# Four residual graph layers on 32 graphs: a slot for each operation of the first and last graphs, and another order in the loop

## The edit

In the kernel before, the starts of all graphs lie one period of 40 slots apart, and an operation's slot is start + stage, in the opening, the loop and the closing alike. In the kernel after, the period is 160 slots; an operation's stage counts for the loop only, and each operation carries two lists more: its slots for the first graphs (those ahead of the loop) and its slots for the last graphs (those behind it). The operations themselves, their waits, tiles and buffers are the same; what differs is the order on each engine, in the opening, in the loop (by the new stages) and in the closing, and which operations the opening and the closing hold. The diff is shown up to the end of TensorE's part, with three operations of other engines behind it; all others are changed in the same way.

```diff
--- before.py
+++ after.py
@@ -12,10 +12,10 @@
 LN_EPS = 1e-5
 DEG_EPS = 1e-6
 RING = 4
-PERIOD = 40
+PERIOD = 160
 LOOP = (8, 24)
-OPENING = (0, 40, 80, 120, 160, 200, 240, 280)
-CLOSING = (960, 1000, 1040, 1080, 1120, 1160, 1200, 1240)
+OPENING = (-856, 2345)
+CLOSING = (-852, 6221)
 
 
 def resnorm_gnn_stack(nc, x, adj, w0, a0, w1, b1, w2, b2, w3, b3, wg, bg, wc, out):
@@ -147,33 +147,33 @@
         def steps(eng, step):
 
 
-            for s in range(-200, 700):
+            for s in range(*OPENING):
                 step("opening", s)
             with eng.Fori(LOOP[0] // RING, LOOP[1] // RING) as q:
                 for k in range(RING):
                     for s in range(PERIOD):
                         step((q, k), s)
-            for s in range(700, 1700):
+            for s in range(*CLOSING):
                 step("closing", s)
 
-        def start(g):
-
-
-            if g < len(OPENING):
-                return OPENING[g]
-            return CLOSING[g - G] if g >= G - len(CLOSING) else g * PERIOD
-
-        def due(when, s, stage):
+        def due(when, s, stage, early, late):
+
+
+
+
 
 
             lag, at = divmod(stage, PERIOD)
             if when == "opening":
-                for g in range(0, LOOP[0] - lag):
-                    if start(g) + stage == s:
+                assert len(early) == LOOP[0] - lag
+                for g, slot in enumerate(early):
+                    if slot == s:
                         yield g, g % RING, g // RING
             elif when == "closing":
-                for g in range(LOOP[1] - lag, G):
-                    if start(g) + stage == s:
+                assert len(late) == max(0, G - (LOOP[1] - lag))
+                for n, slot in enumerate(late):
+                    if slot == s:
+                        g = n + G - len(late)
                         yield g, g % RING, g // RING
             elif at == s:
                 q, k = when
@@ -227,7 +227,8 @@
             weight("wc", wc_raw[:], wc)
 
             def step(when, s):
-                for g, k, quad in due(when, s, -152):
+                for g, k, quad in due(when, s, -327, (-388, -174, 769, 978, 1122, 1129, 1131, 1232, 1537, 1590,
+                                      1828), (3779, 4060, 4114, 4304, 4491)):
                     if not again(g, 4):
                         continue
 
@@ -237,7 +238,8 @@
                     sp.wait_ge(res_ok[0], g - 3)
                     load(quad, k)
 
-                for g, k, quad in due(when, s, 140):
+                for g, k, quad in due(when, s, 838, (1292, 1624, 1848), (4039, 4063, 4118, 4183, 4498, 4512, 4905,
+                                      4972, 5042, 5333, 5546, 5654, 5768)):
                     sp.wait_ge(x4_ok, g + 1)
                     sp.dma_start(out_g[quad, k], x4[k][:]).then_inc(stored[k], 16)
 
@@ -291,51 +293,59 @@
                 mm.then_inc(done, 1)
 
             def step(when, s):
-                for g, k, quad in due(when, s, 28):
+                for g, k, quad in due(when, s, 15, (-192, -38, 92, 231, 330, 475, 607, 817), (3646, 4023, 4088, 4220,
+                                      4296, 4437, 4621, 4750)):
                     if again(g):
                         pe.wait_ge(gate_tanh, g)
                     pe.wait_ge(s_ok, g + 1)
                     spread(ps_s[:, 0, :], s_col[k], s_mm)
 
-                for g, k, quad in due(when, s, 37):
+                for g, k, quad in due(when, s, 52, (-856, -106, 46, 176, 232, 457, 575, 826), (3770, 3867, 3959,
+                                      4138, 4380, 4446, 4578, 4746)):
                     if again(g):
                         pe.wait_ge(adjT_ok, g)
                     pe.wait_ge(adj_loaded[k], 16 * quad + 16)
                     turn(ps_adj, adj_in[k], adjT_mm)
 
-                for g, k, quad in due(when, s, 42):
+                for g, k, quad in due(when, s, 84, (46, 178, 207, 385, 563, 735, 931, 1031), (3894, 4145, 4265, 4386,
+                                      4438, 4693, 4808, 4989)):
                     if again(g):
                         pe.wait_ge(res_ok[0], g)
                     pe.wait_ge(x_loaded[k], 16 * quad + 16)
                     pe.wait_ge(e_full, g + 1)
                     product_f32(ps_l0, x_in[k], eT[k % 2], ExT_mm)
 
-                for g, k, quad in due(when, s, 55):
+                for g, k, quad in due(when, s, 112, (177, 433, 842, 993, 1255, 1352, 1382, 2018), (4131, 4153, 4227,
+                                      4446, 4516, 4619, 4622, 5277)):
+                    if first(g):
+                        pe.wait_ge(w_in["wc"], 16)
+                        turn(ps_l3, wc_raw[:, :, 0:F], wc_turned)
+                        turn(ps_u, wc_raw[:, :, F:2 * F], wc_turned)
+
+                for g, k, quad in due(when, s, 121, (62, 192, 316, 496, 589, 776, 990, 1119), (3963, 4157, 4364,
+                                      4426, 4486, 4723, 4828, 5100)):
                     if first(g):
                         pe.wait_ge(w_lo["w0"], 1)
                     pe.wait_ge(ExT_lo, g + 1)
                     product(ps_l0, ExT, W0, l0_mm)
 
-                for g, k, quad in due(when, s, 73):
-                    if first(g):
-                        pe.wait_ge(w_in["wc"], 16)
-                        turn(ps_l3, wc_raw[:, :, 0:F], wc_turned)
-                        turn(ps_u, wc_raw[:, :, F:2 * F], wc_turned)
-
-                for g, k, quad in due(when, s, 75):
+                for g, k, quad in due(when, s, 200, (193, 252, 484, 628, 742, 931, 1090), (3819, 4070, 4304, 4436,
+                                      4609, 4650, 4815, 5042, 5246)):
                     if again(g):
                         pe.wait_ge(h1_full, g)
                     pe.wait_ge(x1_lo, g + 1)
                     pe.wait_ge(adj_lo, g + 1)
                     product(ps_a1, x1_parts, adjT[k], a1T_mm)
 
-                for g, k, quad in due(when, s, 81):
+                for g, k, quad in due(when, s, 227, (205, 360, 517, 712, 789, 980, 1219), (3871, 4105, 4337, 4460,
+                                      4623, 4699, 4836, 5068, 5282)):
                     if first(g):
                         pe.wait_ge(w_lo["w1"], 1)
                     pe.wait_ge(a1T_lo, g + 1)
                     product(ps_a1, W1, a1T, h1_mm)
 
-                for g, k, quad in due(when, s, 94):
+                for g, k, quad in due(when, s, 270, (240, 473, 565, 762, 964, 1029, 1357), (3961, 4174, 4410, 4530,
+                                      4696, 4805, 4960, 5115, 5299)):
                     if first(g):
                         pe.wait_ge(w_lo["w2"], 1)
                     if again(g):
@@ -343,34 +353,40 @@
                     pe.wait_ge(h1_lo, g + 1)
                     product(ps_l1, h1, W2, sup2_mm)
 
-                for g, k, quad in due(when, s, 98):
+                for g, k, quad in due(when, s, 301, (263, 485, 598, 799, 987, 1077, 1801), (3980, 4211, 4426, 4551,
+                                      4721, 4819, 5014, 5143, 5345)):
                     pe.wait_ge(sup2_lo, g + 1)
                     product(ps_l1, sup2, adjT[k], h2_mm)
 
-                for g, k, quad in due(when, s, 108):
+                for g, k, quad in due(when, s, 349, (371, 531, 669, 867, 1014, 1138), (3860, 4031, 4240, 4446, 4614,
+                                      4745, 4895, 5051, 5250, 5393)):
                     if first(g):
                         pe.wait_ge(w_lo["w3"], 1)
                     pe.wait_ge(h2_lo, g + 1)
                     product(ps_l1, h2, W3, sup3_mm)
 
-                for g, k, quad in due(when, s, 120):
+                for g, k, quad in due(when, s, 375, (449, 545, 738, 929, 1015, 1167), (3921, 4093, 4269, 4463, 4626,
+                                      4758, 4956, 5086, 5286, 5419)):
                     pe.wait_ge(sup3_lo, g + 1)
                     product(ps_l1, adjT[k], sup3, o3_mm)
 
-                for g, k, quad in due(when, s, 135):
+                for g, k, quad in due(when, s, 453, (508, 654, 809, 1015, 1090, 1567), (4016, 4195, 4381, 4561, 4749,
+                                      4843, 5047, 5171, 5368, 5437)):
                     if again(g):
                         pe.wait_ge(agg_scaled, g)
                     pe.wait_ge(msg_lo, g + 1)
                     pe.wait_ge(link_ok, g + 1)
                     product(ps_l2, msg, (linkT[k],), a2T_mm)
 
-                for g, k, quad in due(when, s, 140):
+                for g, k, quad in due(when, s, 484, (541, 731, 827, 1035, 1141), (3613, 4052, 4227, 4413, 4610, 4783,
+                                      4914, 5061, 5246, 5393, 5443)):
                     if first(g):
                         pe.wait_ge(w_lo["wg"], 1)
                     pe.wait_ge(a2T_lo, g + 1)
                     product(ps_l2, a2T, WG, agg_mm)
 
-                for g, k, quad in due(when, s, 161):
```

(131 more changed lines are left out.)

167 lines of the change are left out of this document (96 added, 71 removed).

## What the kernel has to compute

```python
def reference(x, adj, L0_gnn_w, L0_gnn_a, L1_gnn_W1, L1_gnn_b1, L1_gnn_W2, L1_gnn_b2, L1_gnn_W3, L1_gnn_b3, L2_gnn_W, L2_gnn_b, L3_gnn_W):
    # x, adj: (32, 256, 256) f32
    ...
    def _L0_gnn_ref(x, A_shape, w, a):
        ...
        y = x @ w
        s = y @ a
        A = s[..., :, None] + s[..., None, :]
        A = jnp.tanh(A / 8.0) * 8.0
        A = jnp.where(A >= 0, A, 0.1 * A)
        A = jnp.exp(A) * A_shape
        A = A / jnp.sum(A, axis=-1, keepdims=True)
        A = A * jnp.sum(A_shape, axis=-1, keepdims=True)
        out = A @ x @ w
        return out
    ...
    def _L1_gnn_ref(batch_graph, adj, W1, b1, W2, b2, W3, b3):
        ...
        def _gcn_layer(x, adj, W, b):
            support = jnp.einsum('bnf,fh->bnh', x, W)
            return jnp.einsum('bnm,bmh->bnh', adj, support) + b
        ...
        x = jax.nn.relu(_gcn_layer(batch_graph, adj, W1, b1))
        x = jax.nn.relu(_gcn_layer(x, adj, W2, b2))
        out = _gcn_layer(x, adj, W3, b3)
        return out
    ...
    def _L2_gnn_ref(inputs, adj, W, b):
        ...
        def _gcn_norm(adj):
            A = (adj != 0).astype(adj.dtype)
            eye = jnp.eye(A.shape[-1], dtype=A.dtype)
            A = jnp.maximum(A, eye)
            deg = A.sum(axis=-1)
            dinv = jnp.where(deg > 0, jax.lax.rsqrt(deg), 0.0)
            return dinv[..., :, None] * A * dinv[..., None, :]
        norm = _gcn_norm(adj)
        h = jnp.einsum('bnf,fo->bno', inputs, W)
        agg = jnp.einsum('bnm,bmo->bno', norm, h)
        return jnp.tanh(agg + b)
    ...
    def _L3_gnn_ref(x, adj, W):
        ...
        deg = jnp.sum(adj, axis=-1, keepdims=True)
        agg = jnp.einsum('bij,bjf->bif', adj, x) / jnp.maximum(deg, EPS)
        cat = jnp.concatenate([x, agg], axis=2)
        out = jnp.einsum('bnf,of->bno', cat, W)
        return jax.nn.relu(out)
    x = _layernorm(x + _L0_gnn_ref(x, adj, L0_gnn_w, L0_gnn_a), axis=-1)
    x = _layernorm(x + _L1_gnn_ref(x, adj, L1_gnn_W1, L1_gnn_b1, L1_gnn_W2, L1_gnn_b2, L1_gnn_W3, L1_gnn_b3), axis=-1)
    x = _layernorm(x + _L2_gnn_ref(x, adj, L2_gnn_W, L2_gnn_b), axis=-1)
    x = _layernorm(x + _L3_gnn_ref(x, adj, L3_gnn_W), axis=-1)
    return x
```

## Baseline

| | before |
|---|---|
| time, median of 3 (lowest to highest) | 699.79 us (698.71 to 702.24) |
| profiled execution: its own time, its span | 703.37 us, 701.6 us |
| TensorE matmuls busy | 657.9 us, 94%, 5081 matmuls |
| TensorE weight loads busy | 629.7 us, 90% |
| VectorE busy | 570.5 us, 81% |
| ScalarE busy | 531.0 us, 76% |
| GpSimd busy | 402.3 us, 57% |

### Its profile

How to read it: one execution, slowest core, us unless ns; L and a number is a source line. 1 busy time by engine, 2 the same in 40 slices (tenths; PEclk the granted TensorE clock), 3 DMA queues, 4 the chain that set the end, 5 groups by cost and what they waited for, 6 DMA issues and landing times. The chain is left out here.

```text
span 701.6 us, 15967 instructions
## 1 busy us (share of the span) xinstructions
PE 657.9 (94%) x5081; PEld 629.7 (90%) x5081; DVE 570.5 (81%) x1840; ACT 531.0 (76%) x1128; POOL 402.3 (57%) x714
## 2 busy tenths in 40 slices
PE   5688999999999999999999999999999999998854
PEld 4577999999999999999999999999999999998754
DVE  3477889988888889988888899888898899887542
ACT  3557788888888888888888888888888888887432
POOL 2435566665656666566666666656666666655321
PEclk9899999999999999999999999999999999999975
DMA  8101111001111111011111110011111100000000
GB/s 255 37 31 31 32 46 47 17 30 46 47 46 46 45 45 32 12 45 45 45 45 45 45 45 19 26 46 46 46 46 46 46 18 16 2 16 17 16 15 30
DMA packets 29059, 28.29 MB, mean 40 GB/s; under 512 B 2256, under 2 KB 28752, under 8 KB 29008
## 3 DMA queue, kind: packets, MB, share of 16 engines
q1 hardware_dynamic: 29008, 27.67, 12.5%
HBM read 19.27 MB, written 8.39 MB: 39 GB/s over the span
## 5 line engine op out<-in xcount | busy, mean ns | idle before, releaser
L411 ACT ACTIVATE x<-res,shift,rstd 128x256 f32<-128x256 f32 x256 | 139.5, 594 | 39.7 <-POOL shift L844 39.7
L619 DVE BATCH_NORM_STATS2 stats<-res 128x6 f32<-128x256 f32 x256 | 95.8, 416 | 1.6 <-POOL res L898 1.2
L842 POOL TENSOR_TENSOR rstd<-var_eps,minus_half 128x2 f32<-128x2 f32 x128 | 88.8, 694 | 0.1
L837 POOL TENSOR_TENSOR var_eps<-mean_var,eps 128x2 f32<-128x2 f32 x128 | 25.7, 201 | 104.2 <-DVE mean_var L626 104.2
L278 PE MATMUL ps_l<-w_hi,h_hi 128*128 128x256 f32 x256 | 75.9, 296 | 5.8 <-POOL h_lo L832 5.8
L832 POOL TENSOR_TENSOR adjT_lo<-adjT_full,adjT_hi 128x512 fp32r<-128x512 f32 x32 | 47.9, 1498 | 50.0 <-ACT adjT_hi L406 50.0
L278 PE MATMUL ps_l<-w_hi,h_lo 128*128 128x256 f32 x256 | 72.6, 284 | 0.0
L278 PE MATMUL ps_l<-w_lo,h_hi 128*128 128x256 f32 x256 | 72.5, 283 | 0.0
L898 POOL TENSOR_TENSOR res<-agg,x 128x512 f32<-128x512 f32 x32 | 41.3, 1291 | 51.9 <-ACT agg L572 51.9
L406 ACT ACTIVATE sup_hi<-ps_l 128x512 fp32r<-128x512 f32 x64 | 37.6, 588 | 36.2 <-PE ps_l L278 36.2
L289 PE MATMUL ps_l<-eT,x_in 128*128 128x256 f32 x256 | 62.4, 388 | 2.3 <-DVE eT L653 2.3
(11 more groups left out here) (141 smaller groups left out, 2785.2 us busy)
## 6 DMA issues: line engine op xcount, KB each, us to landing
x_in<-in_x_dram SPq DMA_DIRECT2D x32, 256.0 KB, 2.8
adj_in<-in_adj_dram SPq DMA_DIRECT2D x32, 256.0 KB, 3.1
out_dram<-x SPq DMA_DIRECT2D x32, 256.0 KB, 2.2
w_raw<-in_L_gnn_W_dram SPq DMA_DIRECT2D x3, 256.0 KB, 6.2
wc_raw<-in_L_gnn_W_dram SPq DMA_DIRECT2D x1, 512.0 KB, 7.7
w_raw<-in_L_gnn_w_dram SPq DMA_DIRECT2D x1, 256.0 KB, 2.7
b_rows<-in_L_gnn_b_dram SPq DMA_DIRECT2D x2, 128.0 KB, 5.3
bg_rows<-in_L_gnn_b_dram SPq DMA_DIRECT2D x2, 128.0 KB, 5.5
```

Source lines behind the costliest of these rows:

```text
L411: ins = act.activation(dst[:, rt, :], res[n][:, rt, :], ACT.Identity, bias=shift[n][:, rt:rt + 1], scale=rstd[n][:, rt:rt + 1])
L619: ins = dve.bn_stats(stats[n][:, rt, :], res[n][:, rt, :])
L842: pool.tensor_tensor(rstd[n][:], var_eps[n][:], minus_half2[:], ALU.pow).then_inc(rstd_ok[n], 1)
```

## A guess before measuring

The prediction took TensorE to bound the kernel in the middle, with losses at both ends. Head 6 us, tail 3.5 us and loop 0 summed to about 10 us, so 690 us, between 679 and 699.

## Measured

Faster: a run takes 1.2% less time than it did.

| | before | after |
|---|---|---|
| time, median of 4 runs each (lowest to highest) | 700.42 us (698.71 to 702.24) | 692.52 us (691.11 to 693.04) |
| ratio after / before, 95% interval | | 0.9884 (0.9853 to 0.9914) |
| profiled execution: span | 701.6 us | 689.3 us |
| TensorE matmuls busy | 657.9 us | 651.1 us |

The kernel became faster by 7.9 us. The profiled execution of before was one of its longer ones (703.37 us), so the two traces differ by 12.3 us, more than the medians do.

The account below looks back on a forecast made before the run.

Parts of the forecast that it names:

- head: Opening: 30 more matmuls ahead of the first graph's last product save 4 us, the clock 2 us; 6 us in all.
- tail: Closing: the last graph's first adjacency product starts 4.5 us earlier, its chain about as long; 3.5 us gained.
- loop: Middle of the kernel: dependent products sit about as far apart as before, so 0 us gained.
- Clock: Opening, 20 to 60 us: filled waits mean less time at the granted clock of 0.83 and 0.91; 2 us gained.
- the way to a slower kernel: Loop: one product per graph waits 1.44 us for a GpSimd remainder, 23 us over 16 rounds, 713 us; slower 0.09.

## Afterwards

### Why the time came out in the predicted range, with two terms of the sum wrong

The kernel went from 700.4 to 692.5 us (ratio 0.9884, 0.9853 to 0.9914). The prediction, 690 us from 679 to 699, was right in total. Its sum was a head of 6 us, a tail of 3.5 us and a loop of 0. Measured are a head of 10.3 us, a loop of 0, and a tail that lost 1.9 us behind the new opening and gained 1.6 us behind the old one, so about 0 with its sign open. That the sum came so close was in part luck: a head that was too small and a tail that was too large made up for each other.

**The main cause is the new order of the opening.** With the opening and the loop new and the closing in its old order the kernel took 690.7 us; with the loop alone new 701.0 us; with the loop and the closing new 699.4 us. So the opening is worth 10.3 us, the closing about 2 us at most either way, and the loop nothing that can be measured. In the traces, TensorE had issued 457 matmuls by 80 us instead of 372: 85 x 0.125 us = 10.6 us of work that no longer has to be done later, in a kernel whose TensorE is busy nearly without a break from there to about 600 us.

**Head: right in kind, too small.** The prediction counted that 30 more matmuls stand ahead of the first graph's last product, 4 us, and added 2 us for the clock; it held that the first graph's chain could hardly be shortened by an order. The count is right (419 instead of 389 start ahead of it in the traces, 15 dummies of either kernel included); that the chain stays as long failed. The first starts of ScalarE's copy z, of VectorE's remainder of it and of the first graph's last product, which needs both (the first number behind the durations, in us), before and then after:

```profile
L406 ACT ACTIVATE z_hi<-ps_l x32: 575/580/597, 76.4 to 689.5; 128x512 fp32r<-128x512 f32 x32
L613 DVE TENSOR_TENSOR z_lo<-ps_l,z_hi x32: 679/681/691, 77.9 to 690.1; 128x512 fp32r<-128x512 f32 x32
L278 PE MATMUL ps_l<-z_hi,adjT_hi x128: 277/281/415, 82.1 to 693.1; 128*128 128x256 f32 x128
```
```profile
L425 ACT ACTIVATE z_hi<-ps_l x32: 572/594/607, 72.9 to 677.5; 128x512 fp32r<-128x512 f32 x32
L661 DVE TENSOR_TENSOR z_lo<-ps_l,z_hi x32: 658/686/693, 74.4 to 678.1; 128x512 fp32r<-128x512 f32 x32
L280 PE MATMUL ps_l<-z_hi,adjT_hi x128: 277/281/384, 75.5 to 680.8; 128*128 128x256 f32 x128
```

The last product begins at 75.5 us instead of 82.1, although the first graph's first norm comes 2 us later (25.6 instead of 23.6 us). From the z copy to that product it is 2.6 us instead of 5.7. In the old kernel the remainder is done at 77.9 + 0.7 = 78.6 us, and the product starts 3.5 us later, behind other graphs' matmuls that stand ahead of it in TensorE's program; in the new one it is 75.5 - 75.1 = 0.4 us. An order can shorten a chain, by what the chain waits behind other graphs' work. A last product that comes 6.6 us earlier, and 30 x 0.125 = 3.75 us of more work ahead of it, make 10.4 us, which is the 10.6 us of the count at 80 us.

**The early work on later graphs is needed too.** With every operation of the fifth and later graphs held until the first graph's last products were through, the new kernel took 707.1 us, 14.6 us more and longer than the old kernel (700.4 us). The first graph's last product still began at 78.1 us there, 4.0 us earlier than in the old kernel, so 4.0 of the 6.6 us came from the order of the first four graphs among themselves. Only 38 matmuls, 4.7 us, no longer stood ahead of that product; the rest of the loss came behind it, where TensorE was busy for 14.3 of 20 us because the fifth graph had nothing ready. A count of what stands ahead of one product misses that. How much of the 14.6 us the hold itself makes, by bunching that work, stays open.

**Clock: the estimate of 2 us fits what was measured.** The prediction had put 2 us of the head down to a higher granted clock in filled waits. The old kernel with 84 dummy matmuls in its waits took 697.8 us against 700.3 (ratio 0.9955, 0.9934 to 0.9975), 2.5 us less. The first graph's product with the first layer's weights, in the old kernel and then in the one with the dummies:

```profile
17.35 0.41 PE L278 MATMUL ps_l<-w_lo,ExT_hi 128*128 128x256 f32 x1
17.57 0.41 PE L278 MATMUL ps_l<-w_hi,ExT_lo 128*128 128x256 f32 x1
```
```profile
15.30 0.28 PE L278 MATMUL ps_l<-w_lo,ExT_hi 128*128 128x256 f32 x1
15.42 0.28 PE L278 MATMUL ps_l<-w_hi,ExT_lo 128*128 128x256 f32 x1
```

Its matmuls start 0.21 us apart in the old kernel and 0.12 us apart with the dummies; these are the levels of 1.2 and 2.4 GHz. The granted clock tells them apart further on in the old kernel: from 25 to 30 us it is 0.50, and there too matmuls start 0.21 us apart (26.47 to 28.60 us).

```profile
25.00:30.00 5.00, 3.78 (x16) 3.38 (x16) 2.21 (x4) 1.73 (x5) 0.00 (x0) 0.50 0.00 0
```

The Trainium skill states on the page "TensorE: Matmul & The Clock Gate", section "Wait — 56ns, not 53.3ns?", that while the array is cold, starts are N / 1.2 GHz apart, which is 0.213 us for 256 columns as an estimate from that page. The trace agrees with that (0.21 us); its formula for the warm array gives, as an estimate from that page, 109 ns for 256 columns, and the trace shows 0.12 us, so here the measurement decides. In Part 1, under "What's actually happening", the same page of the Trainium skill writes that "the default state is throttled, and activity releases the throttle"; that the dummies, which compute nothing, gave 2.5 us back agrees with it. The new opening, which fills the waits with work that had to be done anyway, gave four times that, and its own part of the clock is within those 10.3 us; it was not measured apart.

**Tail: the step that failed.** The prediction said that the last graph's adjacency product starts 4.5 us earlier, since 36 matmuls fewer stand ahead of it, and kept 3.5 us of that. The order is so, but it took for granted that TensorE stays full on the way there. The copy behind that product (a1T; the last start is the last graph's) in the new kernel, and in the one with the new opening and loop and the old closing:

```profile
L425 ACT ACTIVATE a1T_hi<-ps_a x32: 575/597/602, 31.1 to 630.5; 128x512 fp32r<-128x512 f32 x32
```
```profile
L426 ACT ACTIVATE a1T_hi<-ps_a x32: 575/598/602, 30.1 to 631.1; 128x512 fp32r<-128x512 f32 x32
```

With the new closing it starts 0.6 us earlier, not 4.5 (behind the old opening 1.2 us, 639.8 instead of 641.0 us). The stretch from 460 us to there, in the new kernel and then in the one with the old closing:

```profile
460.00:628.80 168.80, 164.86 (x1327) 160.75 (x1326) 149.84 (x479) 134.78 (x292) 102.19 (x183) 1.00 0.09 29
```
```profile
460.00:628.80 168.80, 168.66 (x1349) 162.82 (x1349) 147.74 (x480) 138.81 (x295) 105.25 (x188) 1.00 0.10 31
```

The new closing issues 22 matmuls fewer on the way, 2.75 us of the 4.5; 9 more, 1.1 us, were already missing at 460 us. TensorE's waits from 460 to 629 us in the new kernel, none of which the old closing has:

```profile
PE ps_l L280 <- DVE ExT_lo L661: 1.0, 1, 1.0
PE ps_l L280 <- DVE sup_lo L661: 1.0, 1, 1.0
PE ps_l L280 <- issue: 0.8, 1, 0.8
PE ps_a L280 <- DVE a1T_lo L661: 0.5, 1, 0.5
PE ps_l L291 <- DVE eT L704: 0.4, 1, 0.4
```

The longest of them, 1.04 us, in full:

```profile
500.50 0.60 PE L257 MATMUL ps_l<-eye,x 128*128 128x128 f32 x4
502.14 0.39 PE L280 MATMUL ps_l<-w_hi,ExT_hi 128*128 128x256 f32 x1 [1.04 <-DVE ExT_lo L661]
...
500.76 0.60 ACT L425 ACTIVATE ExT_hi<-ps_l 128x512 fp32r<-128x512 f32 x1 [0.23 <-PE ps_l L291]
...
501.39 0.69 DVE L661 TENSOR_TENSOR ExT_lo<-ps_l,ExT_hi 128x512 fp32r<-128x512 f32 x1 [0.30 <-ACT ExT_hi L425]
```

Between the product that makes ExT and the one that needs it, ScalarE takes 0.60 us for the copy and VectorE 0.69 us for the remainder, and here only 4 matmuls of other work stand between them in TensorE's program; in the old closing there are 24 for every graph. The second wait of this length, 0.98 us for sup_lo at 622.6 us, is of the same kind: 4 matmuls stand in between, in the old closing 20. These two are 2.0 of the 3.7 us that TensorE waits in all; what lies behind the other 1.7 us isn't shown. Before both remainders VectorE stood idle for the copy (0.30 and 0.97 us), so a full VectorE did not cause them, although it is busier in places (19.3 of 20 us from 480 to 500 us, 17.7 with the old closing). So the prediction's tail lacked a term: of the loop it said that dependent products sit about as far apart as before, but of the closing it didn't ask.

Behind the a1T copy the last graph's chain is as long as before, as predicted: 689.3 - 630.5 = 58.8 us, with the old closing 689.4 - 631.1 = 58.3 us. A closing with wider distances wasn't tried. With the closing new the time came out 1.9 us longer behind the new opening and 1.6 us shorter behind the old one: the effect is within about 2 us of 0, and why its sign turns is open.

**Loop and the way to a slower kernel.** The loop was predicted at 0, and with the loop alone new the kernel took 701.0 us (ratio 1.0005, 0.9988 to 1.0022). The feared 713 us, one product of each graph waiting for GpSimd, would have shown there: instead TensorE issued 2400 matmuls from 160 to 460 us, 2394 in the kernel before.

### What to carry to other kernels

Where one engine bounds the middle, the start is worth what that engine could have done by the time it is full: count its instructions up to there in both orders, and look both at what fills the waits and at what is ready behind them. At the other end, a gain counted from what stands ahead of one operation holds only while the bounding engine stays full: look in the new order, too, for products that stand too close behind the ones that they need (here 4 matmuls where there had been 20 or 24). Measure opening, loop and closing each by itself: here the sum of the prediction was right only because a head that was too small and a tail that was too large made up for each other.

### What the runs showed of the hardware that was not expected

Dummy matmuls in the waits of a kernel that otherwise did the same work gave 2.5 us of 700 back, though they too take time on TensorE. The granted clock of the profile's stretches does not show all of the slower level: in the kernel before the stretch from 0 to 20 us has a granted clock of 1.00, while the matmuls at 17 us start 0.21 us apart.
